# Biases as products, half batches in the first attention, and another grouping in the dense layer

**Profiler page.** One profiled execution on the slowest core, in us unless ns is written; L12 is line 12 of the kernel. 1 busy time (PEld: TensorE's weight loads), 2 busy tenths in 40 slices (PEclk: granted clock), 3 DMA queues, 4 the chain that ended last, 5 costly groups with the idle time before them and its releaser, 6 DMA issues.

```text
span 322.7 us, 6738 instructions; the slowest of 8 cores (316.2 to 322.7 us)
## 1 busy us (share of the span) xinstructions
PE 276.5 (86%) x2638; PEld 197.6 (61%) x2638; DVE 222.5 (69%) x570; ACT 178.2 (55%) x363; POOL 126.6 (39%) x140
## 2 busy tenths in 40 slices
PE   0969789879999999889886994999988798889993
PEld 0746338536888887436652683788885588456662
DVE  1586987674767778666556898758816764668995
ACT  2212044634967985375806976556772697145551
POOL 2334142994000002247524433656511494226652
PEclk9995599979999999999959999999999655699999
DMA  7996000050074661000000000000000000000000
GB/s 171 283 341 229 1 0 0 3 225 39 3 260 142 228 202 81 2 0 2 4 2 0 0 2 0 2 3 3 2 2 0 2 2 3 1 2 0 2 2 33
DMA packets 3590, 18.38 MB, mean 57 GB/s; under 512 B 823, under 2 KB 1119, under 8 KB 2023
## 3 DMA queue, kind: packets, MB, share of 16 engines
q1 hardware_dynamic: 3415, 17.71, 16.5%
q10 hardware_dynamic: 144, 0.25, 0.2%
HBM read 17.69 MB, written 0.26 MB: 56 GB/s over the span
## 4 chain that ended last, share of the span: by engine, by line
PE 65%; DVE 14%; ACT 11%; POOL 4%; issue 4%; DMA 2%; SPq 0%; DVEq 0%; ACTq 0%
PE PS L1909 8%; PE PS L1499 4%; PE PS L2002 3%; ACT MA L767 3%; DVE MA L1160 3%; POOL MA L480 3%; PE PS L2069 2%; PE PS L1896 2%; PE PS L1900 2%; PE PS L2065 2%; PE PS L2066 2%; PE PS L1897 2%; DMA EAR<-in_early 2%; PE PS L1503 2%; PE PS L1505 2%
## 5 line engine op out<-in xcount | busy, mean ns | idle before, releaser
L1909 PEld LDWEIGHTS PS<-W,MA 128*128 128x128 f32 x224 | 29.4, 192 | 4.0
L499 POOL TENSOR_TENSOR MA<-MA 120x1024 f16<-120x1024 f32 x12 | 26.2, 2187 | 12.3 <-ACT MA L705 12.2
L1909 PE MATMUL PS<-W,MA 128*128 128x128 f32 x224 | 29.5, 275 | 0.0
L487 POOL TENSOR_TENSOR ARS<-AVE,EXPO 128x2 f32<-128x2 f32 x4 | 3.2, 794 | 61.5 <-DVE AVE L932 61.5
L1160 DVE TENSOR_REDUCE MA<-PS 128x4 f32<-128x480 f32 x32 | 19.4, 652 | 10.0 <-PE PS L1761 10.0
L730 ACT ACTIVATE MA<-PS,B1P 128x512 f32<-128x512 f32 x32 | 21.9, 683 | 6.0 <-PE PS L1909 3.1
L545 POOL TENSOR_TENSOR MA<-MA 128x512 f16<-128x512 f32 x16 | 18.5, 1158 | 16.3 <-ACT MA L853 16.3
L699 ACT ACTIVATE MA<-PS 120x1024 f32<-120x1024 f32 x16 | 16.4, 1025 | 4.8 <-PE PS L1795 3.7
L556 ACT ACTIVATE ANT<-PS 128x256 f32<-128x256 f32 (+2 forms) x16 | 6.4, 409 | 21.9 <-PE PS L1711 8.0
L1499 PE MATMUL PS<-SELX 128*128 128x512 f16 x50 | 17.1, 482 | 1.2 <-issue 1.2
L859 ACT ACTIVATE MA<-PS 128x512 f32<-128x512 f32 x16 | 9.6, 597 | 13.9 <-PE PS L2069 13.9
(11 more groups left out here) (387 smaller groups left out, 887.8 us busy)
## 6 DMA issues: line engine op xcount, KB each, us to landing
AA<-in_split SPq DMA_DIRECT2D x9, 1024.0 KB, 5.3
W<-in_w SPq DMA_DIRECT2D x2, 2048.0 KB, 19.6
MA<-in_mid SPq DMA_DIRECT2D x1, 1216.0 KB, 12.0
ROW<-in_rows SPq DMA_DIRECT2D x1, 512.0 KB, 7.8
SELX<-in_select SPq DMA_DIRECT2D x1, 512.0 KB, 17.6
EAR<-in_early SPq DMA_DIRECT2D x1, 384.0 KB, 6.4
X<-in_x SPq DMA_DIRECT2D x1, 256.0 KB, 5.3
LAT<-in_late SPq DMA_DIRECT2D x1, 256.0 KB, 17.6
```

What stands on the lines that cost most here:

```text
L499: pool.tensor_tensor(ETL[u % 3][0:S2], ET[u % 2][0:S2], ETH[u % 3][0:S2], ALU.subtract).then_inc(sem["at_etl"], 1)
L1909: last = mm(bank((4, 0)[(e - 1) % 2], N * b, N * b + N), HID[:, c, N * b:N * b + N], W2[:, e - 1, c, :], start=(c == 0 and b == 0), stop=( ...
```

**Old kernel.**

| what | value |
|---|---|
| time, median of 3 runs (lowest to highest) | 325.13 us (322.88 to 326.14) |
| the profiled execution: its time, and the span of its slowest core (core 1) | 324.47 us, 322.7 us |
| spans of the 8 cores | 316.2 to 322.7 us |
| busy share of PE, DVE, ACT, POOL | 86%, 69%, 55%, 39% |
| share of the chain that ended last: PE, DVE, ACT, POOL | 65%, 14%, 11%, 4% |
| first attention, from the first projection to its output product (chain) | 7.71 to 38.09 us |
| the dense layer's two products (chain) | 45.23 to 52.07 us |
| last update of x in `a1`, statistics for `m1` after it | to 64.6 us, to 65.8 us |
| first product of `m1` | 72.4 us |
| granted PE clock in 8:16, 16:24, 24:32, 32:40, 40:48, 48:56 us | 1.00, 0.97, 0.50, 0.50, 0.96, 1.00 |
| the two operations of a split of the context on POOL (`va3`) | 0.69, 1.19 us |
| loads of x (256 KB) and of the early weights (384 KB), issue to landing | 5.3, 6.4 us |

**Task.**

```python
def _L0_xattn_ref(x, y, Wq, bq, Wk, bk, Wv, bv, Wp, bp):      # 16 heads of 8
    q = jax.nn.softmax(_heads(x @ Wq.T + bq), axis=-1)
    k = jax.nn.softmax(_heads(y @ Wk.T + bk), axis=-1)
    v = _heads(y @ Wv.T + bv)
    k_cumsum = jnp.sum(k, axis=-2, keepdims=True)
    D_inv = 1.0 / jnp.sum(q * k_cumsum, axis=-1, keepdims=True)
    kv = jnp.einsum('bhnd,bhne->bhde', k, v)
    out = q + jnp.einsum('bhnd,bhde->bhne', q, kv) * D_inv
    out = out.transpose(0, 2, 1, 3).reshape(x.shape[0], x.shape[1], C)
    return out @ Wp.T + bp

def _L0_ffn_ref(x, fast_b, w_fc, w_proj, u, v, gate):         # 128 -> 512 -> 128
    def _bitlinear(x, w_latent):
        scale = clip(mean(abs(w_latent), axis=1, keepdims=True), 1e-05, None)
        tern = jnp.clip(jnp.round(w_latent / scale), -1.0, 1.0)
        w = w_latent + jax.lax.stop_gradient(tern - w_latent)
        return x @ (w * scale).T
    h = _bitlinear(x, w_fc) + gate * (x @ v.T @ fast_b.T @ u.T)
    r = jnp.maximum(h, 0.0)
    return _bitlinear(r * r, w_proj)

    x = x + _L0_xattn_ref(_layernorm(x), ctx_1024, ...)
    x = x + _L0_ffn_ref(_layernorm(x), ...)
    x = x + _L1_xattn_ref(_layernorm(x), ctx_1024, ctx_1024, mask, ...)
    x = x + _L1_ffn_ref(_layernorm(x), ...)      # 8 experts, "m1" in the kernel
    ...
```

**Modification.**

- The biases of the first attention's k, v and q come from one-row products that start the accumulation of each projection; the additions on DVE are gone.
- q is not divided by its sum before the products: the division's factor comes from 16 more columns of the same product, and POOL multiplies q by it.
- Quotients, transposes, output product, statistics and normalisation go by halves (two batches each).
- The dense layer's first product goes in four units, each of two batches and two groups of 128 columns (before: four batches and one group); the second product does one half of the batches and then the other.
- The ternary weights are made with fewer operations, in another order, partly on POOL instead of DVE. The split of the context for `a2` goes behind `slot_xn` on POOL. The products for `k3`, `a1w` and `o2` go behind the dense layer's first product.
- Three groups of `warm_up` products (5, 6 and 4) go away, one of 3 comes in, and all of them are 384 columns wide instead of 512.
- The early weights and `mid` are loaded in two parts each, in another order; `c` is loaded later.

```diff
+EARLY, N_EARLY = columns(wk0=D, idn=128, wq0=D, wv0=D, wp0=D, bd=D)
+EARLY_A, MID_A = 3 * D, 1024
 KEEP, N_KEEP = columns(rank=E1, selh=H, sel=E1, v1=D, wg1=E1, gamma=E1, beta=E1, b2=E1, b1=4 * E1, norm_g=1,
...
 BROADCAST = len(ROWS)
...
+BIASES = BROADCAST * D
...
 
 
 PER = {}
@@ -81,8 +84,8 @@
...
@@ -430,9 +437,6 @@
             pool.wait_ge(*ready("k2h"))
             pool.tensor_tensor(KHL["a2"][:, 1, :], CT[:, :, :].rearrange("p b n -> p (b n)"), KHL["a2"][:, 0, :],
                                ALU.subtract).then_inc(by("k2l"), 1)
-            pool.wait_ge(loaded["c"], 16)
-            split("a2", C[:, :, :])
-
...
-
-            w, half, scale = mid("pj"), HALF[:, 1, :], SCL[1]
-            pool.wait_ge(*ready("compared"))
-            step(pool.tensor_tensor(half, ABS[:, 1, :], half, ALU.subtract))
-            step(pool.tensor_tensor(half, half, w, ALU.subtract))
-            step(pool.tensor_tensor(half, half, w, ALU.add))
-            pool.tensor_tensor(WPJ[:, :, :].rearrange("p c d -> p (c d)"), half, scale, ALU.mult).then_inc(by("wpj"), 1)
-
-            rstd(a1, "a1", 1)
+            pool.wait_ge(*ready("compared", 1))
+            step(pool.tensor_tensor(HALF[:, 0, :], ABS[:, 0, :], HALF[:, 0, :], ALU.subtract))
+            pool.tensor_tensor(HALF[:, 0, :], HALF[:, 0, :], SCL[0], ALU.mult).then_inc(by("fcw"), 1)
+
+            for h in range(2):
+                pool.wait_ge(sem["a1_din"], h + 1)
+                q = QK[:, 0, 2 * h:2 * h + 2, :].rearrange("p b (h d) -> p b h d", h=H)
+                pool.tensor_tensor(q, q, DIN[:, 2 * h:2 * h + 2, H:2 * H].unsqueeze(3).to_broadcast([128, 2, H, HD]),
+                                   ALU.mult).then_inc(sem["a1_qn"], 1)
+
+            def spreads(j):
+
+                for h in range(2):
+                    pool.wait_ge(sem["a1_mv"], 6 * j + 3 * h)
+                    pool.tensor_tensor(ARS[:, 2 * h:2 * h + 2], AVE[:, 2 * h:2 * h + 2], EXPO[:, 0:2], ALU.pow).then_inc(sem["a1_rs"], 1)
+
+            spreads(1)
+
+            pool.wait_ge(*ready("compared", 2))
+            step(pool.tensor_tensor(HALF[:, 1, :], ABS[:, 1, :], HALF[:, 1, :], ALU.subtract))
+            pool.tensor_tensor(WPJ[:, :, :].rearrange("p c d -> p (c d)"), HALF[:, 1, :], SCL[1], ALU.mult).then_inc(by("wpj"), 1)
 
...
             gain(0)
 
...
+            spreads(2)
...
+
+            pool.wait_ge(loaded["c"], 16)
+            split("a2", C[:, :, :])
...
-            kq = QK[0:S2, 1, :, :]
-            wait("k", 2)
-            act.activation(kq, kq, ACT.Exp).then_inc(sem["a1_kexp"], 1)
             wait("xn_ps", 1)
...
+            kq = QK[0:S2, 1, :, :]
+            wait("sub", 1)
+            act.activation(kq, kq, ACT.Exp).then_inc(sem["a1_exp"], 1)
             act.wait_ge(*ready("ones"))
+            wait("kv_ps", 2)
+            copy(VV[0:S2, :, 0:D], bank4(0, D, S2), "a1_copied")
...
-            wait("q", 3)
+            act.activation(ABS[:, 0, :], RAW[:, 0:F0], ACT.Abs).then_inc(by("abs"), 1)
+            wait("sub", 2)
             act.activation(QK[:, 0, :, :], QK[:, 0, :, :], ACT.Exp).then_inc(sem["a1_exp"], 1)
...
+            for h in range(2):
+                wait("ot_ps", h + 1)
+                copy(ANT[:, 2 * h:2 * h + 2, :], half4(2 + h), "a1_copied")
...
+                def less(ps, dst, at):
+
+                    heads = ps.rearrange("p b (h d) -> p b h d", h=H)
+                    high = QKM[0:ps.shape[0], at:at + 64].rearrange("p (b h) -> p b h", b=NB)
+                    step(dve.tensor_reduce(high, heads, AX.X, ALU.max))
+                    dve.tensor_tensor(dst.rearrange("p b (h d) -> p b h d", h=H), heads,
+                                      high.unsqueeze(3).to_broadcast([ps.shape[0], NB, H, HD]), ALU.subtract).then_inc(sem["a1_sub"], 1)
...
                 after("kv_ps", 1)
-                dve.tensor_tensor(kq, bank4(3, 128, S2), BC[0:S2, BK0, :].unsqueeze(1).to_broadcast([S2, NB, D]),
-                                  ALU.add).then_inc(sem["a1_k"], 1)
-                after("k", 1)
-                step(dve.tensor_reduce(high, heads, AX.X, ALU.max))
...
-                dve.tensor_tensor(VV[0:S2, :, 0:D], bank4(0, 128, S2), BC[0:S2, BV0, :].unsqueeze(1).to_broadcast([S2, NB, D]),
-                                  ALU.add).then_inc(sem["a1_vv"], 1)
-
-                q = QK[:, 0, :, :]
-                qheads = q.rearrange("p b (h d) -> p (b h) d", h=H)
+                less(bank4(3, 128, S2), kq, 64)
                 after("q_ps")
-                dve.tensor_tensor(q, bank4(2), BC[:, BQ0, :].unsqueeze(1).to_broadcast([128, NB, D]), ALU.add).then_inc(sem["a1_q"], 1)
-                after("q", 1)
-                dve.tensor_reduce(QKM[:, 0:64], qheads, AX.X, ALU.max).then_inc(sem["a1_q"], 1)
-                after("q", 2)
-                dve.tensor_tensor(qheads, qheads, QKM[:, 0:64].unsqueeze(2).to_broadcast([128, 64, HD]),
-                                  ALU.subtract).then_inc(sem["a1_q"], 1)
...
-                after("exp")
-                dve.tensor_reduce(QKS[:, 0:64], qheads, AX.X, ALU.add).then_inc(sem["a1_qk"], 1)
-                after("kn", 2)
+                less(bank4(2), QK[:, 0, :, :], 0)
+                after("exp", 1)
+                step(dve.tensor_reduce(total, heads, AX.X, ALU.add))
+                step(dve.reciprocal(inverse, total))
                 dve.tensor_tensor(heads, heads, inverse.unsqueeze(2).to_broadcast([S2, 64, HD]), ALU.mult).then_inc(sem["a1_kn"], 1)
-                after("qk", 1)
-                dve.reciprocal(QKR[:, 0:64], QKS[:, 0:64]).then_inc(sem["a1_qk"], 1)
-                after("qk", 2)
-                dve.tensor_tensor(qheads, qheads, QKR[:, 0:64].unsqueeze(2).to_broadcast([128, 64, HD]),
...
+                def compare(k):
+
+                    w = RAW[:, F0 * k:F0 * k + F0]
+                    dve.scalar_tensor_tensor(ABS[:, k, :], w, 2.0, SCL[k], ALU.mult, ALU.is_gt)
+                    dve.scalar_tensor_tensor(HALF[:, k, :], w, -2.0, SCL[k], ALU.mult, ALU.is_gt).then_inc(by("compared"), 1)
+
...
+                dve.wait_ge(*ready("scales", 1))
+                compare(0)
+
+                def quotients(h):
+
                     after("num_ps", h + 1)
-                    ps = bank((0, 1)[h]).rearrange("p (b n) -> p b n", b=2)
-                    last = dve.reciprocal(DIN[:, 2 * h:2 * h + 2, :], ps[:, :, D:D + H])
-                last.then_inc(sem["a1_o"], 1)
-                after("o", 1)
-                for h in range(2):
-                    ps = bank((0, 1)[h]).rearrange("p (b n) -> p b n", b=2)
+                    ps = bank(h).rearrange("p (b n) -> p b n", b=2)
+                    dve.reciprocal(DIN[:, 2 * h:2 * h + 2, :], ps[:, :, D:D + 2 * H]).then_inc(sem["a1_din"], 1)
+                    after("din", h + 1)
                     for b in range(2):
...
-                last.then_inc(sem["a1_o"], 1)
-                after("o", 2)
-                dve.tensor_tensor(OO[:, :, :], OO[:, :, :], QK[:, 0, :, :], ALU.add).then_inc(sem["a1_o"], 1)
-                step(dve.tensor_tensor(ABS[:, 0, :], ABS[:, 0, :], half, ALU.subtract))
-                step(dve.tensor_tensor(ABS[:, 0, :], ABS[:, 0, :], w, ALU.subtract))
-                step(dve.tensor_tensor(ABS[:, 0, :], ABS[:, 0, :], w, ALU.add))
-                step(dve.tensor_tensor(ABS[:, 0, :], ABS[:, 0, :], SCL[0], ALU.mult))
+                                                 DIN[:, 2 * h + b, 0:H].unsqueeze(2).to_broadcast([128, H, HD]), ALU.mult)
+                    step(last)
+
+                def queries_added(h):
+
+                    after("qn", h + 1)
+                    at = slice(2 * h, 2 * h + 2)
+                    dve.tensor_tensor(OO[:, at, :], OO[:, at, :], QK[:, 0, at, :], ALU.add).then_inc(sem["a1_o"], 1)
+
+                quotients(0)
+                queries_added(0)
+                quotients(1)
+                queries_added(1)
+
                 dve.wait_ge(*ready("low_ps"))
-                dve.scalar_tensor_tensor(WFC[:, :], bank(7), GATE, ABS[:, 0, :], ALU.mult, ALU.add).then_inc(by("wfc"), 1)
-
+                dve.wait_ge(*ready("fcw"))
+                dve.scalar_tensor_tensor(WFC[:, :], bank(7), GATE, HALF[:, 0, :], ALU.mult, ALU.add).then_inc(by("wfc"), 1)
+                dve.wait_ge(*ready("sums_ps", 2))
+                dve.tensor_scalar(SCL[1].rearrange("p (c d) -> p c d", c=4), bank(5, 0, 128).unsqueeze(1).to_broadcast([128, 4, D]),
+                                  1.0 / F0, 1e-5, ALU.mult, ALU.max).then_inc(by("scales"), 1)
+                dve.wait_ge(*ready("scales", 2))
+                compare(1)
...
+                def moved(ps, h, j):
+
+                    at = slice(2 * h, 2 * h + 2)
+                    dve.tensor_tensor(x[:, at, :], half4(ps), x[:, at, :], ALU.add).then_inc(sem["a1_x"], 1)
+                    after("x", 2 * j + h - 1)
+                    for b in (2 * h, 2 * h + 1):
+                        last = dve.bn_stats(AST[:, b, :], x[:, b, :])
```

(191 more changed lines are left out.)

166 lines of the change are left out of this document (50 added, 116 removed).

**After the run.** The kernel needs nearly the same time, 0.48% more.

The changed kernel took 326.75 us (median of 20 runs, 325.34 us the lowest), the kernel before 325.44 us (20 runs): 1.0048 times as long, 95% interval 1.0026 to 1.0071. So it is slower by half a per cent, where 319.6 us were forecast.

A forecast was written before the change was run, and what follows sets the result against it. It took the first 40 us as bound by a chain through DVE and PE, not loads; x ready about 7.4 us earlier, less 1.9 us lost on POOL, left 5.5 us, giving 319.6 us, range 314.5 to 325.

The forecast's parts named there:

- the earlier start, less the bias products that PE gains: Kernel start: smaller first load and no five warm-up products, less PE's added bias products, gain 1 us.
- The softmax of q: First attention's chain: q's bias addition (0.70 us) and softmax sum, reciprocal and product leave it, together 2.4 us gained.
- Moving transposes and small products: Between keys times values and the next product: q's transposes and two small products leave, estimated gain 2.0 us.
- Halves: After the quotients: halves let output product, statistics and normalisation overlap, gain about 2.5 us.
- POOL's multiplication: At the quotients: they now wait for POOL's multiplication of q, loss 0.5 us.
- The dense layer even: Dense layer: three products moved between its halves cost about 1.2 us; the finer order gives about that back.
- The split on POOL: Before the experts: the context's split now stands behind POOL's slot work, 1.19 and 0.69 us, loss 1.9 us.
- The rival: Through the dense layer: fewer filling products leave PE at low clock, 6.8 us more, 326 us; no chance of its own.

**Why the prediction was wrong.**

The forecast was 319.6 us, 5.5 us faster; measured were 326.75 us against 325.44 us.

**The main cause.** The change starts each of the projections of k, v and q with a bias product that has a single row. With these TensorE's clock stays at 1.2 GHz for much longer: it first rose at 24.5 to 26.4 us on five of eight cores, where it had risen at 9.8 to 16.8 us before; on the other three it rose at 10.4 to 11.4 us and fell again after 3.4 us. The projections took 12.4 us on the five cores, against a mean of 8.1 us before. With the same products over 128 rows, 127 of them zeros, the clock rose by 10.6 us on all cores, the projections took 7.6 us (mean of the four cores whose die was undisturbed) and the kernel took 0.986 times as long as the one before (0.975 to 0.997, from two runs; 0.9855 on another chip, 0.980 to 0.991, with POOL's multiplication of q moved as well, which gained nothing). And three such one-row products alone, put into the kernel before, made it 6.4 us slower than three of 128 rows did (331.89 against 325.53 us), though the first of each takes the same 2.03 us. That pair shows that the row count, and not the length, is what counts.

**The step that failed: "the earlier start, less the bias products that PE gains: 1 us" of gain.** The smaller first load gave its part, the first projection started 1.2 us earlier (5.7 us against 6.9 us, means of eight cores). But q's last projection product started at 17.0 us against 15.1 us, so 1.9 us were lost instead of 1 us gained. The bias products were given no price of their own; on core 6, the slowest, each took 2.03 to 2.07 us. That they change the clock itself was not thought of, and the table of the kernel before, which shows the full clock for 8 to 16 us where core 1 was at the low one, did not suggest it.

**The softmax of q, 2.4 us of gain.** DVE did lose these operations, but the stretch from there to keys times values took 6.8 us instead of 6.4: PE's sums of absolute weights and transposes in front of that product, 4.6 us at the low clock on core 6, took their place on the chain. With the bias products over 128 rows the stretch took 4.2 us. So the term came out, 2.2 us, only where the clock was up.

**Moving transposes and small products, 2.0 us of gain.** It gave 2.6 us: the stretch between keys times values and the numerator product went from 4.9 to 2.3 us.

**Halves, 2.5 us of gain, and 0.5 us of loss for POOL's multiplication.** This failed too: from the numerator product to the start of the dense layer took 16.0 us, 0.3 us more than before, where 2.0 us less were forecast. DVE sat idle for 2.3 us until POOL had done two operations on weights and the first half of q. With 128-row biases and POOL's multiplication put first, that wait fell to 0.29 us and the dense layer started no earlier (this stretch took 16.3 to 16.9 us, against 16.0 us without the edit), since DVE then waited 1.24 us for the weights and still had four operations on them ahead of x. The halves did not overlap in front of the dense layer either. PE's program has the transposes of both halves ahead of the layer's first product, so that product waited for the second half's normalisation, and this took 2.64 us where the first half's took 0.60 us. It ran beside two operations of POOL. These are the timeline lines of core 6 of the changed kernel, DVE and POOL:

```profile
39.67 0.60 DVE L1067 TENSOR_SCALAR AN<-X,AMV,ARS 128x128 f32<-128x128 f32 x2
...
40.54 1.27 POOL L474 TENSOR_TENSOR AA<-SET,AA 128x512 f32<-128x512 f32 x1
40.60 2.64 DVE L1067 TENSOR_SCALAR AN<-X,AMV,ARS 128x128 f32<-128x128 f32 x2 [0.33 <-POOL ARS L469]
...
41.89 1.28 POOL L475 TENSOR_TENSOR WPJ<-AA,MHT 128x512 f32<-128x512 f32 x1
```

The first half was done by 40.27 us and the second by 43.24 us; the dense layer's first product started at 43.98 us. That an operation of POOL can slow one of DVE was shown by the kernel with POOL's multiplication first: a DVE addition of 256 columns took 1.40 us beside a 512-column operation of POOL, and 0.42 us with POOL idle, on all eight cores. The Trainium skill, "SBUF — State Buffer", section "SBUF: two separate sides", says that DVE and GpSimd take a shared pair of ports by an exclusive lock held for a whole instruction, if the DVE operation is in a performance mode with two ports or reads two inputs from SBUF. The durations fit that, as each slowed operation ended 0.1 to 0.3 us after the one of POOL beside it. One overlap does not fit: a small operation of POOL ran from 39.84 to 40.56 us beside the first half, whose second piece still took only 0.34 us. So that the lock is the reason is a reading and not shown: no run shows which mode the normalisation used, and no run moved the two POOL operations away from it.

**The dense layer even.** Its two products took 8.2 us instead of 7.7, the three inserted products included, and from there to the last update of x 11.5 us instead of 12.1 us: together about 0.1 us gained, where a loss and a gain of about 1.2 us had been set against each other.

**The split on POOL, 1.9 us of loss.** Wrong in mechanism. The stretch to the experts grew by 0.4 us (mean of eight cores), and moving the split away, in the kernel with 128-row biases, changed nothing on an undisturbed core (7.3 us both times), though POOL did begin its part 1.03 us earlier. PE sets that start: a third key expansion now stands behind the second attention, where two stood before, 0.6 us of ScalarE each. On the cores whose clock did not fall in this stretch it grew by more, from 6.5 us (five cores) to 7.3 us (seven); on the others it took 8.0 to 8.2 us before and 8.7 us after, so part of the mean is the clock. That the longer stretch comes from the third expansion is read from the order in the trace and was not tried.

**The rival.** The forecast named a low clock for want of filling products, which would last through the dense layer and give 326 us. The time came out so by luck, not that way: the dense layer ran at full clock on the slowest core (its first product took 3.61 us, 3.70 us before), and without the filling products but with 128-row biases the clock rose by 10.6 us.

**The sum.** Up to the experts' first product the terms came out as -1.9, -0.4, +2.6, -0.3, +0.1 and -0.4 us of gain. That adds up to a start 0.3 us later than before, 69.2 instead of 68.9 us, where 5.5 us earlier were forecast. With the bias products over 128 rows it started at 62.8 us (four undisturbed cores of one execution), 6.1 us earlier. That this lies near the forecast of 5.5 us is in part luck: the halves gave 2.3 us less than forecast even there, and the split (1.4 us), the start (0.9 us) and the moved products (0.8 us) came out better than forecast.

**What stays open.** Between the experts' start and the end, in code that did not change, the cores took 251.9 us on average in the changed kernel and 251.0 us before; the slowest one, core 6, took 254.3 us and had a fall of its clock at 139 us that no other core had. Why was not tried. It is also not known why the clock rose early on three cores and late on five in one execution, nor by what the one-row products hold it down. The moments of the rise were read in one profiled execution of each kernel.

**What to carry to other kernels.**

A product with one row costs as much time as one with 128 and, near the start of a kernel, may also keep the clock of everything around it low. If a bias is to be added on TensorE before the clock is up, give the product all rows (zeros did here), or add the bias where it costs no product. When work moves off one engine, see which queue now stands ahead of the waiting instruction: here DVE's savings were taken by PE's sums, and POOL's wait by DVE's own weight work. When work is cut into halves, see whether the next engine's program takes them one by one: here it waited for both. And when the metric is the slowest of several cores, compare cores by stage before comparing kernels.

**What the runs showed that was not expected.**

- PE issued products without a gap for 13 us (6.23 to 19.1 us on core 6) and its clock did not rise; about half of that time went to one-row products.
- The same program showed both behaviours in one execution: rise at 10.4 to 11.4 us on three cores (and a fall 3.4 us later), at 24.5 to 26.4 us on five. In the kernel before, with one-row products added, all eight rose late (24.7 to 26.4 us).
- Three products of 128 rows and 512 columns, 1.0 to 2.0 us each, added ahead of the projections of the kernel before, cost nothing measurable (ratio 1.0015, 0.9983 to 1.0047).
- With equal rows the zeros counted: an operand with 127 rows of zeros raised the clock as early (8.1 to 10.6 us) as one full of data (9.4 to 12.8 us).
